# One-head maximum by TensorE, late products in halves, ranking one-hots shared, expert weights and attention sums asked for sooner

## The edit

Five edits, in the order of the program:

- First layer: from tile 12 on the two matmuls of a tile are split. PE begins eight tiles (12 to 19) with the half that is ready, in eight slots (the four of `row` and the four banks of `acc`), and then ends each with the late half; tiles 20 to 24 are begun one by one. Slot `i` of `row` waits for the copy of tile 8 + `i`.
- One-head layer: the maximum over partitions is made by PE and DVE. DVE puts the 128 maxima on a diagonal, PE multiplies it with ones, so that every partition gets all 128, and DVE takes the largest. POOL makes the ones. Also an Exp of one column stands on ACT ahead of the last `elu_exp`; nothing reads its result.
- Ranking: the second product of `named` goes to ACT (a Copy scaled by the partition's number), and PE waits for it as well.
- Expert weights: SP asks for the first five right after `s_tile`, ahead of the diagonal's store and the four loads; DVE takes 1 from the diagonal before it waits for the second weights and biases.
- Attention: ACT copies the sums before the bounded Exp of unit 4, and PE waits for each of the two copies by itself.

```diff
 def slot(t):
+    if t >= EARLY:
+        i = (t - EARLY) % (2 * SLOTS)
+        return row[:, i // 2, i % 2, 0:F + 1] if i < SLOTS else acc[:, i - SLOTS, 0:F + 1]
     return row[:, t % SLOTS // 2, t % 2, 0:F + 1]
+def begin_late(pe, t):
+    if t == EARLY:
+        pe.wait_ge(s_y, 3)
+        pe.wait_ge(s_free, 2 * ROUNDS)
+    i = (t - EARLY) % (2 * SLOTS)
+    if t >= EARLY + 2 * SLOTS:
+        pe.wait_ge(s_h, t - 2 * SLOTS + 1)
+    elif i < SLOTS:
+        pe.wait_ge(s_h, EARLY - SLOTS + (i - EARLY) % SLOTS + 1)
+    half_product(t, 1 - last_k, True)
+def end_late(pe, t):
+    if t == EARLY:
+        pe.wait_ge(s_last, 2)
     if t == (CW + LAST_CUT) // P:
         pe.wait_ge(s_last, 4)
+    half_product(t, last_k, False).then_inc(s_proj, 1)
...
-for t in range(NT):
+for t in range(EARLY):
     project(pe, t)
+for t in range(EARLY, EARLY + 2 * SLOTS):
+    begin_late(pe, t)
+for t in range(EARLY, NT):
+    if t >= EARLY + 2 * SLOTS:
+        begin_late(pe, t)
+    end_late(pe, t)
...
 # one-head layer: DVE, POOL, PE, ACT
+dve.wait_ge(s_es, 2)
+nc.vector.tensor_scalar(top_diag, ident[:, :], top_es[:, 0:1], None, ALU.mult).then_inc(s_es, 1)
 dve.wait_ge(s_all, 1)
+nc.vector.tensor_reduce(most[:, :], flip[:, 0:P], AX.X, ALU.max).then_inc(s_most, 1)
+dve.wait_ge(s_most, 1)
...
-pool.wait_ge(s_es, 2)
-nc.gpsimd.partition_all_reduce(most[:, :], top_es[:, :], P, RMAX).then_inc(s_all, 1)
+nc.gpsimd.memset(ones, 1.0).then_inc(s_ones, 1)
...
 make_row(0)
+pe.wait_ge(s_ones, 1)
+pe.wait_ge(s_es, 3)
+nc.tensor.matmul(flip[:, 0:P], ones, top_diag, start=True, stop=True).then_inc(s_all, 1)
...
+nc.scalar.activation(table[:, :], bias[:, 0:1], ACT.Exp)
 elu_exp(act, NTC - 1)
...
 # experts: SP, PE, ACT, DVE
-    sp.wait_ge(s_less, 1)
+def first_weights_of(j):
+    at = tile_expert(mybir.EngineType.SP, of_sp, j, KF)
+    if j >= WB:
+        sp.wait_ge(s_up, j - WB + 1)
+    sp.dma_start(ring[:, j % WB, :, :], first_weights[:, bass.ds(at, KF), :]).then_inc(s_w1[j % WB], 16)
+sp.wait_ge(s_tile, 1)
+for j in range(WB):
+    first_weights_of(j)
+sp.wait_ge(s_less, 1)
 sp.dma_start(diag, d[:, :].unsqueeze(2)).then_inc(s_diag, 16)
 (four loads: w_kv twice, bk, bv)
-sp.wait_ge(s_tile, 1)
-for j in range(TILES):
+for j in range(WB, TILES):
+    first_weights_of(j)
...
+pe.wait_ge(s_named_p, s // NT + 1)
...
+for j in range(2):
+    half = slice(j * NT, (j + 1) * NT)
+    act.wait_ge(s_hi, j + 1)
+    nc.scalar.activation(named[:, half, 1, :], hi[:, half, :], ACT.Copy, scale=spare[:, 0:1]).then_inc(s_named_p, 1)
...
-    for u in range(2):
-        ins = nc.vector.tensor_tensor(named[:, half, u, :], hi[:, half, :],
-                                      parts[:, 2 if u else j, :].unsqueeze(2).to_broadcast([P, NT, TILES]), ALU.mult)
+    nc.vector.tensor_tensor(named[:, half, 0, :], hi[:, half, :],
+                            parts[:, j, :].unsqueeze(2).to_broadcast([P, NT, TILES]), ALU.mult).then_inc(s_named, 1)
...
-dve.wait_ge(s_wt, 16 * NW)
 dve.wait_ge(s_diag, 16)
 nc.vector.tensor_scalar(d[:, :], d[:, :], -1.0, None, ALU.add).then_inc(s_less, 1)
+dve.wait_ge(s_wt, 16 * NW)
...
 # attention: PE, ACT
-if t == 0 and r:
-    pe.wait_ge(s_free, 2 * r)
 pe.wait_ge(s_w, U // 2 + 1)
 for p in range(2):
+    if t == 0 and r:
+        pe.wait_ge(s_free, 2 * (r - 1) + p + 1)
...
+    if t == SUMS_AT and r:
+        copy_sums(act, r - 1)
     if not both_by_dve(pair):
         (the bounded Exp)
     if t == PROJECT_AT and r + 1 < ROUNDS:
         read_q(act, r + 1)
-    if t == SUMS_AT and r:
-        copy_sums(act, r - 1)
```

More of the change, by code:

```diff
@@ L900, in slot, with half_product @@
         def slot(t):
+            if t >= EARLY:
+                i = (t - EARLY) % (2 * SLOTS)
+                return row[:, i // 2, i % 2, 0:F + 1] if i < SLOTS else acc[:, i - SLOTS, 0:F + 1]
             return row[:, t % SLOTS // 2, t % 2, 0:F + 1]
+        def half_product(t, k, first):
+            return nc.tensor.matmul(slot(t), XT[:, k, t * P:(t + 1) * P], g2.wx[:, k, :], start=first, stop=not first)
         def last_piece(i):
@@ L911, in project @@
                 pe.wait_ge(s_exp, ROUNDS * PARTS)
+            if t >= SLOTS:
+                pe.wait_ge(s_h, t - SLOTS + 1)
+            for k in range(KF):
+                ins = half_product(t, k, k == 0)
+            ins.then_inc(s_proj, 1)
+        def begin_late(pe, t):
             if t == EARLY:
                 pe.wait_ge(s_y, 3)
+                pe.wait_ge(s_free, 2 * ROUNDS)
[7 more added lines that the diff above has]
+            if t == EARLY:
                 pe.wait_ge(s_last, 2)
@@ L1145, in stage_gat_one_head @@
         top_es = core.sb(ctx, "top", [P, 1])
+        table = core.sb(ctx, "exp_of_bias", [P, 1])
         most = core.sb(ctx, "greatest", [P, 1])
@@ L1152, in stage_gat_one_head @@
         normed = core.sb(ctx, "normed", [P, TC, F])
+        ones, top_diag = normed[:, 0, 0:P], normed[:, 1, 0:P]
         parts = core.sb(ctx, "parts", [P, 3, NT])
@@ L1161, in stage_gat_one_head @@
         (s_b, s_rt, s_row, s_exp, s_rho, s_w, s_used, s_inv, s_raw, s_relu, s_ey, s_elu, s_x, s_stats, s_mean, s_var, s_std, s_scale,
-         s_norm, s_flip, s_xt, s_lg, s_logit, s_top, s_index, s_store, s_first, s_pad, s_es, s_all, s_bias, s_av, s_msg) = (core.sem(n) for n in (
+         s_norm, s_flip, s_xt, s_lg, s_logit, s_top, s_index, s_store, s_first, s_pad, s_es, s_all, s_bias, s_av, s_msg,
+         s_ones, s_most) = (core.sem(n) for n in (
              "bias_in", "router_in", "row_made", "rho_raw", "rho_made", "w_made", "w_used", "inv_made", "acc_read",
@@ L1550, in stage_experts @@
         (s_wt, s_dve, s_pair, s_e, s_both, s_rank, s_tile, s_lo, s_named, s_ix, s_node,
-         s_flip, s_xt, s_up, s_h, s_gelu, s_down, s_y, s_diag, s_less) = (core.sem(n) for n in (
+         s_flip, s_xt, s_up, s_h, s_gelu, s_down, s_y, s_diag, s_less, s_hi, s_named_p) = (core.sem(n) for n in (
              "weights_in", "dve", "pair_ready",
              "exp_made", "choice_made", "ranked", "tile_experts_made", "row_hot", "nodes_placed", "nodes_found", "nodes_ready",
-             "flipped", "rows_t_made", "up_made", "hidden_biased", "gelu_made", "down_made", "y_made", "diag_in", "diag_less"))
+             "flipped", "rows_t_made", "up_made", "hidden_biased", "gelu_made", "down_made", "y_made", "diag_in", "diag_less",
+             "tiles_of_pairs_hot", "nodes_placed_by_partition"))
         s_g = [core.sem("rows_in") for _ in range(GX)]
@@ L1587, in _ @@
                     sp.dma_start(d[:, :].unsqueeze(2), diag).then_inc(s_diag, 16)
-                    sp.wait_ge(s_less, 1)
+                def first_weights_of(j):
[7 more added lines that the diff above has]
+                sp.wait_ge(s_less, 1)
+                with nc.allow_non_contiguous_dma(reason="diagonal"):
                     sp.dma_start(diag, d[:, :].unsqueeze(2)).then_inc(s_diag, 16)
@@ L1863, in _ @@
                     half = slice(j * NT, (j + 1) * NT)
-                    link(nc.vector.tensor_tensor(hi[:, half, :], num16[:, 0:TILES].unsqueeze(1).to_broadcast([P, NT, TILES]),
-                                                 cutf[:, 1, half].unsqueeze(2).to_broadcast([P, NT, TILES]), ALU.is_equal))
-                    for u in range(2):
-                        ins = nc.vector.tensor_tensor(named[:, half, u, :], hi[:, half, :],
-                                                      parts[:, 2 if u else j, :].unsqueeze(2).to_broadcast([P, NT, TILES]), ALU.mult)
-                    ins.then_inc(s_named, 1)
+                    nc.vector.tensor_tensor(hi[:, half, :], num16[:, 0:TILES].unsqueeze(1).to_broadcast([P, NT, TILES]),
+                                            cutf[:, 1, half].unsqueeze(2).to_broadcast([P, NT, TILES]), ALU.is_equal).then_inc(s_hi, 1)
+                    dve.wait_ge(s_hi, j + 1)
+                    nc.vector.tensor_tensor(named[:, half, 0, :], hi[:, half, :],
+                                            parts[:, j, :].unsqueeze(2).to_broadcast([P, NT, TILES]), ALU.mult).then_inc(s_named, 1)
                     nc.vector.tensor_tensor(lo[:, half, :], num16[:, :].unsqueeze(1).to_broadcast([P, NT, P]),
```

6 lines of the change are left out of this document (1 added, 5 removed).

## The program it belongs to

```python
x = x + L0_gnn(layernorm(x))    # attention over edges: 8 heads, then ELU, then 1 head, then ELU
x = x + L0_ffn(layernorm(x))    # 8 experts, the best 2 for each node
x = x + L1_gnn(layernorm(x))    # 8 heads, scores clipped to +-10, then an MLP
x = x + L1_ffn(layernorm(x))    # 4 experts, the best 2, and a shared MLP

# L0_gnn, each of its two parts
h = x @ W;  es = sum(h * a_src);  ed = sum(h * a_dst)
e = leaky_relu(es[src] + ed[dst], 0.2);  alpha = softmax of e over the edges of one dst
out = segment_sum(h[src] * alpha, dst) + b;  out = elu(out)

# L1_gnn
score = clip((q[dst] * k[src]).sum(-1) / sqrt(32), -10, 10)
ex = exp(score - max);  out = segment_sum(ex * v[src], dst) / segment_sum(ex, dst)
```

## The kernel as it stood

| | |
|---|---|
| median of 3 runs | 3475.85 us (3472.43 to 3479.15) |
| the profiled execution | 3469.32 us; its span 3467.5 us |
| mean granted clock of TensorE | 0.941 |
| busy | PE 2922.7 us (84%), DVE 2647.4 (76%), ACT 2140.8 (62%), POOL 249.4 (7%) |
| one-head layer | 1396.8 to 1735 us |
| experts | 1735 to about 2070 us |
| attention | about 2072 to 3042 us |

### Profiler output for the unedited kernel

One profiled execution on the slowest core, in us unless ns is written; L12 is line 12 of the kernel. 1 busy time (PEld: TensorE's weight loads), 2 busy tenths in 40 slices (PEclk: granted clock), 3 DMA queues, 4 the chain that ended last, 5 costly groups with the idle time before them and its releaser, 6 DMA issues. The chain is left out here.

```text
span 3467.5 us, 42698 instructions
## 1 busy us (share of the span) xinstructions
PE 2922.7 (84%) x15473; PEld 1563.0 (45%) x15474; DVE 2647.4 (76%) x2631; ACT 2140.8 (62%) x2651; POOL 249.4 (7%) x379
## 2 busy tenths in 40 slices
PE   3225777899898988899869969999999999979998
PEld 2212333333333333788759942333233233357775
DVE  8888999799999997454442349999999999944333
ACT  3100378799999997011123349999999999924433
POOL 0000000000000000000035400110110011000000
PEclk9557999999999999999979989999999999989999
DMA  2000145677776765444167554332333333210000
GB/s 59 0 0 12 71 157 198 212 238 229 224 236 216 233 220 159 174 156 139 45 199 213 176 183 126 91 91 89 94 92 93 91 94 90 79 67 23 8 8 15
DMA packets 199232, 424.85 MB, mean 123 GB/s; under 512 B 35929, under 2 KB 133457, under 8 KB 199054
## 3 DMA queue, kind: packets, MB, share of 16 engines
q1 hardware_dynamic: 185518, 395.36, 35.7%
q0 software_dynamic: 13536, 27.08, 2.6%
HBM read 354.07 MB, written 61.88 MB: 120 GB/s over the span
## 5 line engine op out<-in xcount | busy, mean ns | idle before, releaser
L992 PE MATMUL acc<-weights_then_messages,messages 128*64 128x391 f32 x3200 | 570.0, 504 | 83.4 <-DVE weights_then_messages L1057 74.3
L2096 PE MATMUL acc<-weights,keys_and_values 128*64 128x448 f32 x2096 | 451.2, 552 | 12.3 <-ACT sums_and_parts L2107 10.3
L992 PEld LDWEIGHTS acc<-weights_then_messages,messages 128*64 128x64 f32 x3200 | 220.7, 138 | 426.2 <-issue 267.3
L2083 PE MATMUL scores<-q,keys_and_values 32*128 32x448 f32 x2800 | 364.9, 591 | 8.7 <-ACT x L2217 4.1
L1054 DVE SCALAR_TENSOR_TENSOR weights_then_messages<-rho,kappa,counts 128x1564 f32<-128x1564 f32 x200 | 368.2, 1841 | 0.0
L1057 DVE TENSOR_TENSOR weights_then_messages<-weights_then_messages,counts 128x1564 f32<-128x1564 f32 x200 | 356.9, 1785 | 11.8 <-ACT weights_then_messages L1015 11.7
L1013 ACT ACTIVATE weights_then_messages<-rho,wx 128x1564 f32<-128x1564 f32 x200 | 318.2, 1591 | 33.6 <-PE acc L992 31.8
L1015 ACT ACTIVATE weights_then_messages<-weights_then_messages,kappa 128x1564 f32<-128x1564 f32 x200 | 320.4, 1602 | 6.5
L664 PE MATMUL acc<-weights_then_messages 128*128 128x400 bf16 x1024 | 228.0, 352 | 86.2 <-ACT acc L640 42.6
L2254 DVE SCALAR_TENSOR_TENSOR weights<-weights,x 128x3584 f32<-128x3584 f32 x75 | 291.9, 3893 | 2.8 <-DVE weights L2247 0.2
L1400 PE MATMUL acc<-weights_then_messages,weights 128*128 128x257 f32 x1250 | 278.5, 383 | 17.0 <-DVE weights L1246 13.1
(11 more groups left out here) (382 smaller groups left out, 4189.0 us busy)
## 6 DMA issues: line engine op xcount, KB each, us to landing
counts<-edge_counts SPq DMA_DIRECT2D x200, 782.0 KB, 4.4
x<-edge_counts SPq DMA_DIRECT2D x264, 224.0 KB, 2.7
edge_counts<-counts_out SPq DMA_DIRECT2D x40, 1000.0 KB, 4.2
counts<-edge_counts SPq DMA_DIRECT2D x24, 1600.0 KB, 7.5
w_first<-in_L_ffn_W_dram SPq DMA_DIRECT2D x57, 512.0 KB
counts<-edge_counts SPq DMA_DIRECT2D x86, 224.0 KB, 2.7
w_second<-in_L_ffn_W_dram SPq DMA_DIRECT2D x8, 512.0 KB, 8.2
normed_rows<-normed SPq DMA_DIRECT2D x5, 640.0 KB, 3.9
```

The costliest lines, as they stand in the source:

```text
L992: ins = nc.tensor.matmul(acc[64 * q:64 * q + 64, m, 0:CP], message(t, head(r, q)), w[:, T % WR, q, m * CP:(m + 1) * CP], start=(t == 0), s ...
L2083: ins = nc.tensor.matmul(sc[:, (n + j // 2) % SR, j % 2, 0:CA], kT[part, r % KF, t * P:(t + 1) * P], q[part, r % 2, :], start=True, stop=True)
L2096: ins = nc.tensor.matmul(acc[64 * e:64 * e + 64, p, 0:CA], msg[:, t, r % KF * 2 + p, D * e:D * e + 2 * D], weights(U // 2)[:, 2 * p + e, U ...
```

## Forecast, written ahead of the run

Stage by stage, the wait ending last was taken to bound: PE in attention, single-instruction chains at stage boundaries. Edits 8.5 + 1.3 + 0.7 + 7.3 + 8.3 = 26.1 us, clock 2.5, total 28.6: from 3475.85 to 3447.2 us, range 3438 to 3457.

## On the chip

Faster: a run takes 0.66% less time than it did.

The changed kernel takes **3449.11 us** (median of five runs), the kernel before beside it 3473.56: ratio **0.9934**, 95% interval 0.9921 to 0.9946. One run of the five, 8535.59 us, counts in the median and not in the ratio; the others lie between 3448.7 and 3452.98. Predicted were 3447.2 us, 3438 to 3457. The profiled execution took 3452.98 us, its span is 3451.2.

A forecast was written before the change was run, and what follows sets the result against it.

The forecast's parts named there:

- One-head maximum: One-head layer's start: matmul and DVE maximum replace POOL's partition reduction, so PE's sums start earlier; 8.5 us saved.
- Exp ahead of the tail: One-head layer's tail: an extra Exp draws ScalarE's table load forward into a wait for PE; 1.3 us saved.
- Late products: End of first layer: only three of eight halves run ahead, since tile 15 waits for tile 11's copy; 0.7 us saved.
- Ranking and weights: Experts' start: ranking 3.2 us shorter, wait for first weights gone, second gather late next; first product 7.3 us earlier.
- Attention: Attention: PE's wait for copies of the sums goes, but the Relu then binds the next scores; 8.3 us saved.
- The clock: PE's pauses at first layer's end and one-head start: one of the two expected to keep the clock; 2.5 us saved.
- both pauses lose the clock: Rival, at first layer's end and one-head start: neither pause keeps the clock; 26.1 us saved, 3449.8 us; chance 18%.
- about even: The same two PE pauses: whether each keeps the higher clock was called a draw with about equal chances.

## Review

### Why the prediction was right, step by step

**One-head maximum, 8.5 us.** 8.7 measured. The multiply hid behind the products, the matmul took 0.39 for 0.35 and the maximum 0.29 for 0.3. What was late next were DVE's weights, as said; the counts did not bind.

**Exp ahead of the tail, 1.3 us.** 1.4 measured. The 2.7 us that a drain beside the load would give, by the Trainium skill (ScalarE: Activation LUTs, What ACT_TABLE_LOAD costs), did not show.

**Late products, 0.7 us.** Three halves ahead, as read from the order on ACT, and PE resumed on the copy of tile 11. The stretch gained 1.5 us, of which the clock gave 0.7: 3.4 us of work at half speed cost 1.7, where it had cost 2.4. So some 0.9 for the edit. The run with tile 11 read first shows the order as the cause: with it moved, all eight halves stand ahead.

**Ranking and weights, 7.3 us.** 7.5 measured. The second gather, the step that set the sum, took 7.04 us where 7.07 were assumed. With both in place the ranking came 3.1 us sooner and the weights gave the rest; alone the two edits gave 1.5 and 4.5, as the ranking alone leaves the weights last.

**Attention, 8.3 us.** 8.4 measured, and 8.1 with these lines alone. The wait for the copies went; 4.4 us came back as waits for the Relu (12.3 less 4.1 and 3.8); the working left 13.9 - 8.3 = 5.6 for them. The delayed Exp cost DVE and PE nothing that shows.

**The clock, 2.5 us.** This is the term that was mis-sized: 0.5 came, 0.7 at the first pause less 0.2 at the second. I counted on one of two pauses to keep 2.4 GHz. The first kept it while PE stood and lost it behind; the second lost it for 5.7 us of work (1407.80 to 1413.5), where before it was 5.3. Of the rivals, the one in which both pauses lose the clock, 3449.8 us, describes this best, and the time, 3449.1, lies there. The draw "about even" did not come out either. Five traces have one or both of these pauses as the changed kernel has them (the changed kernel twice; tile 11 read first; products in the one-head pause; the tail's pause filled). In all eight such pauses, 3.90 to 4.22 us long, the clock fell, in the pause or within 1.4 us behind it, and 3.4 to 5.7 us of work ran at 1.2 GHz. The point of the fall did shift, between 2.2 and 5.3 us after PE's last product, but PE's being back before it did not save the clock. Where a pause at these places was 2.36 us or less, the clock stayed.

The sum put the stages that no line of the change touches at nothing, and there the tail stage was missing: its last pause of 4.83 us was in the trace of before, and a changed clock there costs as much as any of the small edits gains. 426.6 us in one profile was no safe basis, since three other kernels without the attention edit showed 430.

**Sum.** 28.6 predicted, 28.5 in the changed stretches: the 2.0 us that the clock did not give are made up by 1.1 us in the experts' stage, in which I had foreseen nothing and which lies within its scatter (293.8 to 295.5 in all traces), and by tenths elsewhere. That is luck. The medians differ by 24.4 us on the first chip and by 28.0 on the last (3478.51 - 3450.48). The tail takes back about 3 of the 28.5, by 430 and 433; what is left, 1.1 us one way on the first chip and 2.5 the other way on the last, is within the scatter of the first stretch, and no run tests it by itself. The forecast time is off by 1.9 us only, though the saving is off by 4.2, because the median of the kernel before came out 2.3 us lower with two more runs: luck again.

### What to carry to other kernels

For a chain at a stage's boundary, write down which instruction is last for each of its inputs: a gain counts only up to the next input's arrival, and two edits on one boundary have to be tried together. Then list every pause of TensorE that is a few us long, also in stages that are not touched; a shift of the clock there is as large as the gain of a small edit, and a few unread products put into such a pause, 4.05 us of work for 4.83, took 7 us off here; those that ended 4.40 us too early gave nothing. Ask of a slow instruction whether the time is its own or a wait ahead of it: the partition reduction took 0.35 us. Judge a small edit by its stage's time in several traces, since unchanged stages moved by up to 9 us.

### What the runs showed of the hardware

The clock stayed at 1.2 GHz for 15.6 us of nearly unbroken work of TensorE in the changed kernel's tail (3398.04 to about 3413.7, by the windows of 1 us), where the kernel before had 5.5 us (3419.27 to about 3424.7) behind a pause of the same length. Eight traces, of seven kernels with the attention edit or a part of it and no products in the tail, had the low stretch at the same place of the stage, to within 0.9 us, though the stage began anywhere between 3009 and 3040 us; three without it had another pattern in common, and the kernel before a third. The Trainium skill (TensorE: Matmul & The Clock Gate, Part 1) says of the rise of the clock under sustained work that its point varies by some 500 ns either way from run to run; the 0.9 us here do not contradict that. What ties the clock to the stage is open.

POOL stood 9.9 to 10.8 us ahead of the one-head layer's partition reduction in the six traces that have it as in the kernel before, and the reduction took 0.35 to 0.40 us wherever it was needed.
